# A fused layer of linear attention and routed experts: linear attention five units behind softmax attention instead of eight, with its second norm folded into weights and a scale

## The chip, the cores and the metric

The kernel runs on one core of a Trainium2 chip. The metric is the device time of one execution in microseconds (us), the lower the better; of several executions the median counts.

## The reference, cut to what matters

The input has 4 batches of 1024 tokens with 128 features. Two branches read the same layer-normalised input, and their outputs are multiplied.

```python
xn  = layernorm(x)
s   = linear_attention(xn)          # 16 heads of 8, segments of 32 tokens
g   = silu(softmax_block(xn))       # 16 heads of 8, then 8 experts, 2 per token
out = x + s * g

def linear_attention(x):
    xr = x * rsqrt(mean(x * x) + 1e-6) * norm_w          # the second norm
    q, k, v = xr @ Wq.T, xr @ Wk.T, xr @ Wv.T
    pq, pk = elu(q) + 1, elu(k) + 1
    att  = causal_linear_attention(pq, pk, v)            # sums over the tokens before
    gate = softmax over the segments' means and the current one, from x @ Wu.T
    return gate_current * (x + att @ Wo.T) + sum(gate_cached * (pq @ states))

def softmax_block(x):
    x = x + softmax_attention(layernorm(x)) @ w_o        # full, 1024 x 1024 scores a head
    h = layernorm(x); two experts a token by top_k(h @ gate_w)
    return x + sum(weight * (relu(h @ W1[e] + b1[e]) @ W2[e] + b2[e]))
```

## The kernel before

**Units.** Softmax attention is cut into 32 units: a unit is one pair of heads of one batch, so eight units make a batch (`UNITS`, `PAIRS = 8`). In a unit TensorE makes 8 x 2 x 2 score matmuls (`scores`, tile `qs,ks`), ScalarE takes their exponentials (`exps`, line 975, tile `ebuf`), and TensorE multiplies them with the values (`weigh`, `ebuf,vbuf`). For the unit after it the row maxima are made: TensorE makes the scores once more in another layout (`ks,qs`), ScalarE copies a half out with Relu (`DIFFER`, line 994, tile `diff`), and VectorE reduces (`MAXIMUM`, line 1294, `mtop`). A unit ends with `SUMMED`, the copy of the weighted sums to `ot`.

**Linear attention** is cut into 32 tiles of 128 tokens, eight a batch, named by their number v. A tile is a chain of some 19 stages over four engines: SCALED (VectorE multiplies the tile by its second norm's factor, `xsr`, line 1303), NORMED (TensorE transposes the plain tile and the scaled one, lines 1640 and 1641; ScalarE copies them to `xT` and, with `norm_w` as a scale, `xnT`, lines 1022 and 1023), PROJECTED (a matmul with three weights side by side, `wT,xnT`; ScalarE makes `qk_exp`, `qk_pos`, `v_t`, lines 1027 to 1030), PRODUCTS (GpSimd, `qk_min`, `pqk`, `pv`), PREFIX0 and PREFIX1 (`pv,tri` on TensorE, `prod` on VectorE), NUMERATOR (three additions of GpSimd over `prod`, lines 918 to 922), RETRIEVE and RETRIEVED (the same for `prodr` and `hret`), AVERAGED, DIVIDED, OUTPUT.

**Experts.** When a batch's eight units are done, its tokens are routed (stages SHIFT to BIAS2; VectorE does most, RANKS ends with `row_at`), scattered by GpSimd to DRAM rows sorted by expert (SCATTER, 16 indirect DMAs, line 851), and run through 23 expert tiles: ENTER transposes rows (`rows_in`, then ScalarE's `ht`, line 1003), HIDDEN multiplies by `W1` (ScalarE's `hid`, four Relu a tile, line 1011), EXPERT by `W2` (`rows_out`, line 1018). GATHER (16 indirect DMAs of GpSimd, line 862), COMBINE, SILU, DIVIDE, FINAL and STORE end a batch. In the last batch four of seven weight buffers lie in `ebuf`, which softmax attention no longer needs.

**Order.** `PLAN` is one list of all stages. It is sorted by numbers written out in tables: `SCORES_AT` and its like give the place of a stage in a unit, which is 8 long; `LINEAR_AT`, `ROUTE_AT`, `EXPERTS_AT` and `FINAL_AT` do it for the others, and `LAST_...` tables for the last batch. Each engine walks through `PLAN` and issues what is its own, in that order, with semaphores between the engines. Linear tile v stands at `8 * (v + PAIRS)`, so eight units behind the softmax unit of the same number. That leaves the last eight linear tiles, the routing and the experts of the last batch for the time after unit 31, called the tail here. The four spare PSUM banks go round in `PLAN`'s order (`Ring`), so a stage of TensorE also waits until the stage that had the bank before has been read.

Of the kernel before, what the change touches and what calls it, by code (L numbers as in the profile page):

```python
# [103 lines left out]
LINEAR_AT = ((SCALED, -3.73208), (NORMED, -1.79933), (PROJECTED, -0.04574), (PRODUCTS, 0.87703), (MEANS, 1.65644),
    (SEGMENTS, 3.72075), (WEIGHTS, 4.64815), (PREFIX0, 4.82835), (GATES, 6.00301), (PREFIX1, 5.16158), (NUMERATOR,
    6.03076), (STATES, 5.75666), (RETRIEVE0, 7.27610), (RETRIEVE1, 7.83667), (RETRIEVED, 9.66245), (TURN_Q,
    4.24118), (AVERAGED, 6.52106), (DIVIDED, 9.75886), (OUTPUT, 10.67884))

ROUTE_AT = ((SHIFT, 0, -2.62438), (TURN_ON, 0, 0.40819), (MIX, 0, 0.98296), (NORM2, 0, 1.11640), (NORM2, 1,
    1.59647), (NORM2, 2, 2.02997), (NORM2, 3, 2.79119), (NORM2, 4, 4.01936), (NORM2, 5, 4.63771), (NORM2, 6,  # L110
    4.96345), (NORM2, 7, 5.32851), (TURN_Z, 0, 6.07034), (LOGITS, 0, 6.74909), (TOP, 0, 7.22582), (TOP, 1, 8.60990),
# [1627 lines left out]
```

## Time and profile before

| | us |
|---|---|
| median of 3 timed runs | 1546.31 (1540.66 to 1547.85) |
| the profiled execution | 1529.95 |
| its span in the trace | 1528.2 |
| unit 0 to the end of unit 7 (`ot` at 307.5) | 307.5 |
| units 8 to 31 (`ot` at 1318.5) | 1011.0 |
| the tail | 209.7 |

The median lies 1.1% over the profiled execution. In the page, busy times of engines overlap each other, and a group's mean is longer than the distance from one of its matmuls to the next, since matmuls are pipelined. The stretches below are bounded by the copies to `ot`, one at the end of each unit.

### The profile page before, as it was taken

What the parts mean: (1) busy time and instruction counts of PE and PEld (TensorE: products, weight loads), DVE (VectorE), ACT (ScalarE), POOL (GpSimd) and SP (SyncE); (2) the same over time, 40 slices, a digit from 0 to 9 for tenths busy, and PEclk for the clock granted to TensorE, in tenths of its full rate; (3) what the DMA queues carried; (4) which work ended last, traced back from release to release, by engine and by line L of the source; (5) the groups of instructions that cost most, each with busy time, mean ns of one, the idle gap of its engine ahead of it and who ended that gap; (6) DMA issues with size and microseconds to landing.
All of it is one profiled execution on the core that took longest, in us unless ns stands there. A gap on an engine that the chain in (4) does not pass through costs nothing.

```text
span 1528.2 us, 25577 instructions
## 1 busy us (share of the span) xinstructions
PE 1243.9 (81%) x7741; PEld 569.1 (37%) x7741; DVE 948.8 (62%) x3249; ACT 1022.8 (67%) x2145; POOL 553.5 (36%) x682
## 2 busy tenths in 40 slices
PE   3288878888899989977899989978899999757991
PEld 2011212133344444323344444323344444435770
DVE  7445665476567665588767665588555554695555
ACT  0288787975777878865777878865688888413540
POOL 4200203013423252544523252544522222757456
PEclk9589899996899999987999999987899999958995
DMA  2220112000224223200324223210332222115531
GB/s 78 88 69 14 42 42 89 14 14 11 90 82 128 84 89 109 74 28 12 103 80 127 86 77 117 71 31 10 101 87 83 79 81 64 44 40 154 170 95 40
DMA packets 136507, 110.68 MB, mean 72 GB/s; under 512 B 11011, under 2 KB 116404, under 8 KB 136372
## 3 DMA queue, kind: packets, MB, share of 16 engines
q1 hardware_dynamic: 130644, 99.08, 21.9%
q0 software_dynamic: 4096, 8.40, 1.8%
q10 hardware_dynamic: 1632, 1.57, 0.3%
q8 instruction: 64, 1.05, 0.3%
q14 instruction: 71, 0.58, 0.1%
HBM read 79.00 MB, written 29.62 MB: 71 GB/s over the span
## 4 chain that ended last, share of the span: by engine, by line
PE 51%; DVE 23%; ACT 9%; issue 7%; POOL 7%; DMA 2%; SPq 1%; DVEq 0%; POOLq 0%; ACTq 0%
PE psum L1497 47%; DVE diff L1294 7%; ACT ebuf L975 4%; POOL z_rows L851 4%; ACT diff L994 3%; DVE prod L1160 2%; DVE xh L1136 1%; POOL y_rows L862 1%; ACT hid L1011 1%; DVE prodr L1160 1%; PE psum L1586 1%; DVE acc L1483 1%; PE psum L1573 1%; DVE z L1420 1%; DMA qs<-mrows 1%
## 5 line engine op out<-in xcount | busy, mean ns | idle before, releaser
L975 ACT ACTIVATE ebuf<-psum 128x512 f32<-128x512 f32 x1024 | 553.0, 617 | 72.5 <-PE psum L1497 68.5
L1294 DVE CUSTOM_DVE_ANT_0 diff<-psum,diff 128x512 f32<-128x512 f32 x504 | 327.8, 688 | 285.2 <-PE psum L1497 155.6
L1497 PE MATMUL psum<-ks,qs 48*128 48x512 bf16 x1024 | 224.5, 419 | 126.0 <-DVE mtop L1294 51.6
L994 ACT ACTIVATE diff<-psum 128x1024 f32<-128x1024 f32 x252 | 261.0, 1036 | 73.7 <-PE psum L1497 56.3
L1497 PE MATMUL psum<-ebuf,vbuf 128*32 128x512 f32 x2048 | 300.5, 662 | 0.6
L1497 PE MATMUL psum<-qs,ks 51*128 51x512 bf16 x1024 | 250.2, 406 | 23.6 <-ACT ebuf L975 16.4
L1497 PEld LDWEIGHTS psum<-ks,qs 48*128 48x128 bf16 x1024 | 51.6, 94 | 363.3 <-issue 131.6
L871 POOL COPY vbuf<-v_all 128x64 f32<-128x64 f32 x64 | 13.1, 235 | 391.2 <-ACT ot L988 391.1
L918 POOL TENSOR_TENSOR prod<-prod 128x512 f32<-128x512 f32 x32 | 40.8, 1274 | 284.5 <-DVE prod L1160 284.4
L1011 ACT ACTIVATE hid<-psum,b_tile 128x128 f32<-128x128 f32 x368 | 104.8, 369 | 36.7 <-PE psum L1497 35.9
L1497 PEld LDWEIGHTS psum<-qs,ks 51*128 51x128 bf16 x1024 | 64.4, 95 | 174.2 <-ACT ebuf L975 119.1
L1497 PE MATMUL psum<-ht,w_buf 128*128 128x128 f32 x640 | 93.1, 290 | 6.4 <-ACT diff L994 2.0
L1497 PEld LDWEIGHTS psum<-ht,w_buf 128*128 128x128 f32 x640 | 79.9, 196 | 29.7 <-ACT v_t L1030 9.0
L1497 PE MATMUL psum<-pv,tri 128*128 128x288 f32 x256 | 83.1, 450 | 5.0 <-POOL pv L913 3.0
L851 POOL DMA_INDIRECT z_rows<-z,row_at x64 | 65.1, 1017 | 49.4 <-DVE row_at L1203 31.1
L1497 PE MATMUL psum<-w_buf,hid 128*128 128x128 f32 x640 | 79.8, 277 | 0.0
L862 POOL DMA_INDIRECT y_rows<-y_rows_dram,row_at x64 | 61.5, 961 | 43.3 <-issue 42.7
L1497 PEld LDWEIGHTS psum<-w_buf,hid 128*128 128x128 f32 x640 | 75.3, 192 | 2.9 <-issue 2.1
L1497 PEld LDWEIGHTS psum<-ebuf,vbuf 128*32 128x32 f32 x2048 | 41.6, 112 | 81.6 <-issue 61.1
L1160 DVE TENSOR_TENSOR prodr<-psum,pqk 128x512 f32<-128x512 f32 x64 | 44.0, 689 | 43.8 <-PE psum L1497 41.4
L910 POOL TENSOR_TENSOR pv<-pqk,v_t 128x1024 f32<-128x1024 f32 x32 | 64.4, 2011 | 2.5
L904 POOL TENSOR_SCALAR qk_min<-qk_exp 128x256 f32<-128x256 f32 x32 | 27.2, 850 | 84.4 <-ACT v_t L1030 84.3
(264 smaller groups left out, 1863.2 us busy)
## 6 DMA issues: line engine op xcount, KB each, us to landing
w_buf<-in_L_ffn_W_dram SPq DMA_DIRECT2D x160, 256.0 KB
qs<-qk_parts SPq DMA_DIRECT2D x64, 96.0 KB
ks<-qk_parts SPq DMA_DIRECT2D x64, 96.0 KB
ebuf<-in_L_ffn_W_dram SPq DMA_DIRECT2D x24, 256.0 KB, 3.5
...
```

The source lines that it names most:

```text
L851: pool.indirect_dma_start(out=z_dram[:, :], out_offset=bass.IndirectOffsetOnAxis(ap=row_at[:, b % 2, k, t:t + 1], axis=0), in_=z2[:, t, :] ...
L862: pool.indirect_dma_start(out=y_rows[:, k, t, :], out_offset=None, in_=y_dram[0:SLOTS * P, :], in_offset=bass.IndirectOffsetOnAxis(ap=row_ ...
L904: pool.tensor_scalar(qk_min[:, :], qk_exp[:, :], 1.0, None, ALU.min).then_inc(qkmin_ready, 1)
L910: pool.tensor_tensor(pv[:, :, 0:DK * DK].rearrange("p h (k v) -> p h k v", k=DK), keys.unsqueeze(3).broadcast_to([P, H, DK, DK]), vals.uns ...
L918: pool.tensor_tensor(s4[:, :, 0:4, :], s4[:, :, 0:4, :], s4[:, :, 4:8, :], ALU.add).then_inc(tree_step, 1)
L975: act.activation(ebuf[:, g % 2, 2 * half + hd, :], score[n % SCORE_BANKS][:, :], ACT.Exp, scale=ATT_SCALE).then_inc(exp_done, 1)
L994: act.activation(diff_of(i, j), bank[:, 0:2 * HALF].rearrange("p (a n) -> p a n", a=2), ACT.Relu)\
L1011: ins = act.activation(hid[i % HID_BUFS][:, c, :], bank[:, c * P:(c + 1) * P], ACT.Relu, bias=b1_tile[:, b % 2, n, c:c + 1])
L1136: ins = nc.vector.tensor_scalar(normed[:, t, :], source[:, t, :], mv[:, t, 0:1], r13[:, t:t + 1], ALU.subtract, ALU.mult)
L1160: return nc.vector.tensor_tensor(dst[:, h0 * 64:(h0 + 8) * 64].rearrange("p (h k v) -> p h k v", k=DK, v=DK), bank[:, 0:2 * HALF].rearrang ...
L1294: ins = nc.vector.tensor_tensor_reduce(more[:, hd, :], bank[:, hd * HALF:(hd + 1) * HALF], more[:, hd, :], 1.0, LOWEST, ALU.add, ALU.max, ...
L1497: return pe.matmul(dst, lhsT, rhs, start=first, stop=last, **kw)
```

## The change

**Linear attention starts earlier.** `LAG = 5` takes the place of `PAIRS` for linear tiles: tile v runs with unit v + 5. Tiles 0 to 2 come into units 5 to 7, and the tail keeps tiles 27 to 31.

**The second norm is folded in.** `norm_w` is multiplied into the three transposed weights once, at setup (SETUP 3 therefore comes first). The norm's factor `rms_all` is a factor for each token, so it becomes ScalarE's `scale` in the three activations of PROJECTED. SCALED, the second transpose and the copy to `xnT` are gone, in all 32 tiles.

**All tables have new numbers**, of which a few are shown.

```diff
+LAG = 5
-LINEAR_AT = ((SCALED, -3.73208), (NORMED, -1.79933), (PROJECTED, -0.04574), (PRODUCTS, 0.87703), (MEANS, 1.65644),
+LINEAR_AT = ((NORMED, -1.31536), (PROJECTED, -0.08377), (PRODUCTS, 2.46814), (MEANS, 1.48191), (SEGMENTS, 3.62258),
...
-    for j in range(4):
+    for j in (3, 0, 1, 2):
         yield (SETUP, 0, j)
...
-                yield 8 * (v + PAIRS if t < 0 else UNITS) + step, (stage, v, 0)
+                yield 8 * (v + LAG if t < 0 else UNITS) + step, (stage, v, 0)
...
                 elif stage == NORMED:
                     bank = job.take(act)
-                    act.activation(xT[:, :], bank[:, 0:P], ACT.Copy)
-                    act.activation(xnT[:, :], bank[:, P:2 * P], ACT.Copy, scale=nw_col).then_inc(freed["xT_ready"], 1)
+                    act.activation(xT[:, :], bank[:, 0:P], ACT.Copy).then_inc(freed["xT_ready"], 1)
                 elif stage == PROJECTED:
                     bank = job.take(act)
                     need(act, pv_ready, i)
-                    act.activation(qk_exp[:, :], bank[:, 0:2 * D], ACT.Exp)
-                    act.activation(qk_pos[:, :], bank[:, 0:2 * D], ACT.Relu)
+
+                    act.wait_ge(xh_ready, i // HT + 1)
+                    rms = rms_all[:, i:i + 1]
+                    act.activation(qk_exp[:, :], bank[:, 0:2 * D], ACT.Exp, scale=rms)
+                    act.activation(qk_pos[:, :], bank[:, 0:2 * D], ACT.Relu, scale=rms)
...
                     if j == 0:
-                        ins = nc.vector.tensor_copy(flat(wT[:, 0:3, :]), bank[:, 0:3 * P])
+
+                        dve.wait_ge(freed["bank_read"], 1)
+                        ins = nc.vector.tensor_scalar(flat(wT[:, 0:3, :]), bank[:, 0:3 * P], nw_col, None, ALU.mult)
...
-                elif stage == SCALED:
-                    nc.vector.tensor_scalar(xsr[:, :], xs_all[:, i // TILES % 3, i % TILES, :], rms_all[:, i:i + 1], None,
-                                            ALU.mult).then_inc(xs_ready, 1)
...
                 elif stage == NORMED:
-                    pe.wait_ge(xs_ready, i + 1)
-                    pe.transpose(bank[:, 0:P], xs_all[:, i // TILES % 3, i % TILES, :], ident[:, :])
-                    full(pe.transpose(bank[:, P:2 * P], xsr[:, :], ident[:, :]), stage)
+                    pe.wait_ge(xs_done, i // HT + 1)
+                    full(pe.transpose(bank[:, 0:P], xs_all[:, i // TILES % 3, i % TILES, :], ident[:, :]), stage)
```

What the new numbers do is seen where they reorder an engine. **TensorE near the end of the tail, before**; `ht` matmuls are HIDDEN, `hid` matmuls EXPERT, `ident,rows_in` ENTER, the others are of linear tiles 30 and 31:

```order
L1497 MATMUL psum<-ht0,ebuf 128x128 x4
L1497 MATMUL psum<-ebuf,hid3 128x128 x4
L1497 MATMUL psum<-ebuf,hid0 128x128 x4
L1497 MATMUL psum<-state,gT 128x4x64 x2
L1497 MATMUL psum<-ht0,w1_buf0 128x128 x4
L1586 MATMUL psum<-ident,rows_in2 128x128
L1497 MATMUL psum<-carry,pqT 128x144
L1497 MATMUL psum<-v_t,pqk 128x144
L1497 MATMUL psum<-wT,xnT 128x384
L1497 MATMUL psum<-ht1,w1_buf1 128x128 x4
L1497 MATMUL psum<-ebuf,hid1 128x128 x4
```

**TensorE at the same place after the change**:

```order
L1495 MATMUL psum<-ht0,ebuf 128x128 x4
L1584 MATMUL psum<-ident,rows_in0 128x128 x2
L1495 MATMUL psum<-ht1,ebuf 128x128 x4
L1495 MATMUL psum<-w2_buf2,hid1 128x128 x4
L1495 MATMUL psum<-ebuf,hid2 128x128 x4
L1495 MATMUL psum<-ht1,ebuf 128x128 x4
L1584 MATMUL psum<-ident,rows_in1 128x128 x2
L1495 MATMUL psum<-ht0,ebuf 128x128 x4
L1495 MATMUL psum<-ebuf,hid3 128x128 x4
L1495 MATMUL psum<-ebuf,hid0 128x128 x4
```

The last ten expert tiles have no linear matmul between them any more: ENTER of a pair of tiles is followed at once by the HIDDEN that reads what it transposed.

**GpSimd at the very end, before**: the 16 gathers of the last batch with two groups of linear tile 31 among and behind them:

```order
L862 DMA y_rows<-y_rows_dram,row_at 128x128 x4
L918 TENSOR_TENSOR prod<-prod 128x16x32
L920 TENSOR_TENSOR prod<-prod 128x16x16
L922 TENSOR_TENSOR num<-prod 128x128
L862 DMA y_rows<-y_rows_dram,row_at 128x128 x12
L918 TENSOR_TENSOR prodr<-prodr 128x16x32
L920 TENSOR_TENSOR prodr<-prodr 128x16x16
L922 TENSOR_TENSOR hret<-prodr 128x128
```

**GpSimd at the very end after the change**:

```order
L917 TENSOR_TENSOR prodr<-prodr 128x16x16
L919 TENSOR_TENSOR hret<-prodr 128x128
L859 DMA y_rows<-y_rows_dram,row_at 128x128 x16
L926 TENSOR_TENSOR sg_e<-acc,sg_e 128x512
L929 TENSOR_TENSOR sg_e<-sg_e,s_all 128x512
```

Tile 31 is done ahead of the gathers, which stand in one row.

**VectorE in unit 16, before**, between two maxima (`diff,mtop`), where batch 0's COMBINE (`acc`) and batch 1's second layernorm (`bn6_2`, `mv_2`, `rs_2`) meet:

```order
L1406 BN_STATS bn6_2<-x2 128x6 x8
L1314 COPY u_both<-psum 128x256
L1316 TENSOR_TENSOR um<-psum,u_both 128x128
L1319 TENSOR_REDUCE sc<-um 128x1
L1410 BN_AGGR mv_2<-bn6_2 128x2 x8
L1412 TENSOR_SCALAR var_2<-mv_2 128x8
L1085 TENSOR_SCALAR rtmp<-var_2 128x8
L1086 TENSOR_SCALAR rs_2<-rtmp 128x8
L1483 SCALAR_TENSOR_TENSOR acc<-y_rows,w_top,acc 128x128 x4
L1294 ISA diff,mtop<-psum,diff 128x512
```

**VectorE at the same place after the change**:

```order
L1481 SCALAR_TENSOR_TENSOR acc<-y_rows,w_top,acc 128x128 x4
L1312 COPY u_both<-psum 128x256
L1314 TENSOR_TENSOR um<-psum,u_both 128x128
L1317 TENSOR_REDUCE sc<-um 128x1
L1404 BN_STATS bn6_2<-x2 128x6 x4
L1481 SCALAR_TENSOR_TENSOR acc<-y_rows,w_top,acc 128x128 x4
L1408 BN_AGGR mv_2<-bn6_2 128x2 x8
L1410 TENSOR_SCALAR var_2<-mv_2 128x8
L1084 TENSOR_SCALAR rtmp<-var_2 128x8
L1085 TENSOR_SCALAR rs_2<-rtmp 128x8
L1488 TENSOR_SCALAR sg_e<-sg_e 128x128
L1489 RECIPROCAL sg_e<-sg_e 128x128
```

A second COMBINE and one DIVIDE (`sg_e`) have come in ahead of the same maximum; another DIVIDE and the start of TOP have left the unit further on.

## Rows read from the trace of the kernel before

**Rows 1.** The page: span, then busy tenths (PEclk: granted clock) in 40 slices.
```profile
span 1528.2 us, 25577 instructions
...
PE   3288878888899989977899989978899999757991
...
PEclk9589899996899999987999999987899999958995
```

**Rows 2.** Stretches of one unit (units 6, 7, 14, 15, 16, 17), busy us by engine.
```profile
core 0: us, PE busy (x) PEld busy (x) DVE busy (x) ACT busy (x) POOL busy (x), PEclk, DMA share, GB/s
...
253.30:281.00 27.70, 23.07 (x135) 5.16 (x133) 12.13 (x44) 24.37 (x42) 0.41 (x2) 0.94 0.18 60
281.00:307.50 26.50, 21.87 (x137) 5.20 (x133) 12.33 (x45) 24.75 (x44) 2.73 (x3) 1.00 0.07 20
...
573.00:612.10 39.10, 35.99 (x248) 17.56 (x246) 20.37 (x72) 32.97 (x73) 9.11 (x12) 1.00 0.36 108
612.10:647.20 35.10, 32.23 (x219) 13.90 (x217) 20.06 (x70) 30.31 (x64) 19.16 (x21) 1.00 0.23 64
647.20:694.80 47.60, 36.26 (x225) 14.75 (x223) 41.79 (x145) 29.45 (x55) 16.76 (x21) 0.89 0.12 35
...
694.80:744.70 49.90, 39.40 (x208) 15.24 (x204) 40.59 (x138) 28.64 (x54) 28.93 (x31) 0.79 0.23 71
```

**Rows 3.** The same columns for three stretches of the tail.
```profile
1318.50:1390.00 71.50, 38.49 (x187) 27.39 (x187) 57.61 (x188) 9.24 (x27) 48.59 (x51) 0.66 0.27 80
1390.00:1490.00 100.00, 91.20 (x646) 73.98 (x646) 52.36 (x162) 48.64 (x171) 55.07 (x63) 0.97 0.44 124
1490.00:1528.20 38.20, 3.88 (x12) 1.83 (x12) 20.92 (x45) 1.83 (x5) 25.61 (x26) 0.52 0.14 40
```

**Rows 4.** Chain of waits in the tail's expert stretch: start us, us, what.
```profile
1454.75 1.14 ACT hid L1011 x4
...
1456.17 0.61 ACT ht L1003
...
1479.50 2.93 PE psum L1497 x24
```

**Rows 5.** The same chain at the very end.
```profile
1492.06 1.27 POOL prod L918
...
1493.40 0.73 POOL prod L920
...
1494.19 0.45 POOL num L922
...
1516.14 4.52 issue
```

**Rows 6.** Groups of TensorE from 1390 to 1490 us: busy us, mean ns, idle before.
```profile
L1497 PE MATMUL psum<-pv,tri 128*128 128x288 f32 x48 | 14.0, 418 | 1.4 <-POOL pv L913 0.7 <-DVE prodz L1168 0.7
...
L1586 PE MATMUL psum<-ident,rows_in 128*128 128x128 f32 x23 | 4.8, 288 | 0.2 <-DVE prodz L1168 0.2
```

**Rows 7.** Groups of the whole span, the same columns.
```profile
L1491 DVE RECIPROCAL sg_e<-sg_e 128x128 f32<-128x128 f32 x32 | 30.5, 953 | 1.1
...
L1483 DVE SCALAR_TENSOR_TENSOR acc<-y_rows,w_top,acc 128x128 f32<-128x128 f32 x64 | 26.8, 459 | 4.7 <-DMA y_rows<-y_rows_dram,row_at 4.0
...
L1303 DVE TENSOR_SCALAR xsr<-xs_all,rms_all 128x128 f32<-128x128 f32 x32 | 12.9, 403 | 0.4 <-DVE rtmp L1075 0.2
...
L1641 PE MATMUL psum<-ident,xsr 128*128 128x128 f32 x32 | 8.9, 277 | 0.0
```

**Rows 8.** Two copies by tile: duration ns min/median/max, first and last start.
```profile
L1023 ACT ACTIVATE xnT<-psum,cols x32: 356/361/395, 305.0 to 1472.8; 128x128 f32<-128x128 f32 x32
...
L1045 ACT ACTIVATE linT<-psum x32: 272/277/315, 362.3 to 1497.6; 128x128 f32<-128x128 f32 x32
```

**Rows 9.** Two stretches of half clock in units 16 and 17, columns as in rows 2.
```profile
665.70:675.90 10.20, 8.15 (x33) 1.72 (x34) 9.54 (x38) 6.02 (x12) 0.00 (x0) 0.50 0.00 0
...
706.70:727.10 20.40, 18.23 (x71) 7.56 (x72) 17.20 (x58) 8.31 (x16) 7.96 (x8) 0.50 0.06 24
```

More of the change, by code:

```diff
@@ L60 @@
     "scores", "weigh", "summed", "sums", "differ", "maximum", "split", "turn", "load_pair", "load_rows", "values")
-(SCALED, NORMED, PROJECTED, PRODUCTS, MEANS, SEGMENTS, WEIGHTS, GATES, PREFIX0, PREFIX1, STATES, RETRIEVE0, RETRIEVE1,
+(NORMED, PROJECTED, PRODUCTS, MEANS, SEGMENTS, WEIGHTS, GATES, PREFIX0, PREFIX1, STATES, RETRIEVE0, RETRIEVE1,
  NUMERATOR, RETRIEVED, TURN_Q, AVERAGED, DIVIDED, OUTPUT) = (
-    "scaled", "normed", "projected", "products", "means", "segments", "weights", "gates", "prefix0", "prefix1",
+    "normed", "projected", "products", "means", "segments", "weights", "gates", "prefix0", "prefix1",
     "states", "retrieve0", "retrieve1", "numerator", "retrieved", "turn_q", "averaged", "divided", "output")
@@ L102 @@
-SUMMED_AT = 7.64700
-SUMS_AT = 7.98957
-LINEAR_AT = ((SCALED, -3.73208), (NORMED, -1.79933), (PROJECTED, -0.04574), (PRODUCTS, 0.87703), (MEANS, 1.65644),
[L105 to L111, printed above, removed]
-    (RANKS, 0, 10.33444), (OWNERS, 0, 12.44419), (SCATTER, 0, 12.51235), (SCATTER, 1, 12.57183), (SCATTER, 2,
-    12.99374), (SCATTER, 3, 13.96566), (PICK, 0, 13.98024), (TURN_EW, 0, 14.84519), (BIAS2, 0, 17.97708))
@@ L168 @@
[L168 to L171 removed]
+SCORES_AT = ((-0.35552, -0.23910), (-0.04074, 0.96714), (1.08288, 1.82572), (2.97674, 3.59148), (4.32342, 4.58383),
+    (4.86998, 5.11476), (5.42778, 5.98888), (6.50791, 6.92688))
@@ new lines @@
+ROUTE_AT = ((SHIFT, 0, -2.77728), (TURN_ON, 0, 0.38256), (MIX, 0, 1.01939), (NORM2, 0, 1.09233), (NORM2, 1,
+    1.63326), (NORM2, 2, 2.24124), (NORM2, 3, 3.19216), (NORM2, 4, 3.55537), (NORM2, 5, 3.57202), (NORM2, 6,
+    4.81923), (NORM2, 7, 5.34307), (TURN_Z, 0, 6.22958), (LOGITS, 0, 6.57466), (TOP, 0, 7.51269), (TOP, 1, 8.20422),
+    (RANKS, 0, 10.56797), (OWNERS, 0, 11.63022), (SCATTER, 0, 11.65984), (SCATTER, 1, 12.37647), (SCATTER, 2,
+    12.42409), (SCATTER, 3, 12.57095), (PICK, 0, 12.84983), (TURN_EW, 0, 13.56084), (BIAS2, 0, 18.39378))
@@ new lines @@
+LAST_EXPERTS_AT = (16.62776, 17.26250, 17.95041, 17.99235, 19.23816, 19.24374, 22.52343, 23.35134, 23.81751,
[5 rows of a table added]
+LATE_GATHER_AT = (-2.36922, -0.27918, 3.66586, 3.98307, 4.54771, 5.49039, 7.26881, 9.34636)
+LATE_FINAL_AT = ((LOAD_FINAL, 0, -0.62265), (SILU, 0, 5.46332), (DIVIDE, 0, 5.64411), (DIVIDE, 1, 6.01860), (DIVIDE,
+    2, 8.69474), (DIVIDE, 3, 9.56709), (SILU, 1, 10.26287), (FINAL, 0, 10.35040), (DIVIDE, 4, 11.72082), (DIVIDE, 5,
+    11.98861), (DIVIDE, 6, 14.44364), (DIVIDE, 7, 14.81683), (STORE, 0, 17.34963), (FINAL, 1, 17.57855), (STORE, 1,
+    19.89448))
@@ L441, in program @@
         acc = sb("acc", [P, 2, TILES, D])
-        xsr = sb("xsr", [P, D])
         xT = sb("xT", [P, P])
-        xnT = sb("xnT", [P, P])
         qk_min = sb("qk_min", [P, 2 * D])
```

126 lines of the change are left out of this document (60 added, 66 removed), and 20 rows, old and new, of tables (EXPERTS_AT, LAST_EXPERTS_AT).

## The prediction

> **What bounds the kernel now.** I read the slices first, then the stretches unit by unit, then the chain of waits for the tail. The slices [rows 1] show a kernel with three regimes. In batch 0 TensorE is at 8 tenths; in batches 1 to 3 it is at 9 with dips where a batch is routed; in the tail it falls to 5 and 7, goes back to 9, and ends at 1. The stretches [rows 2] say what limits each. Units 6 and 7, with softmax attention alone, have ScalarE busy 24.4 and 24.8 of 27.7 and 26.5 us, so ScalarE sets their length and TensorE has 4.6 us to spare. Unit 14, with a linear tile and four expert tiles, has TensorE busy 36.0 of 39.1 us at full clock: TensorE-bound. Unit 16, where a batch is routed, has VectorE busy 41.8 of 47.6. In the tail [rows 3] the routing stretch is VectorE's (57.6 of 71.5) and the expert stretch TensorE's (91.2 of 100); the last 38 us are gathers and the final arithmetic.
>
> So a linear tile is dearest in the tail's expert stretch and cheapest in units 5 to 7. Three tiles move from the one to the other, and that is the change's main term.
>
> **Three linear tiles leave the expert stretch.** The 48 `pv,tri` matmuls there [rows 6] are eight a tile, so six linear tiles. A dense piece of 24 expert matmuls took 2.93 us [rows 4], 0.122 each; an expert tile has 16 of them, 1.95 us, and 23 tiles take 45 us. ENTER adds 4.8 [rows 6]. What is left of 91.2 is 41.4 us for six linear tiles, 6.9 each. In `PLAN` the new tail runs tiles 27 and 28 beside the routing, as 24 and 25 before, and 29 to 31 beside the experts, where 26 to 31 were. Three times 6.9 is 20.7 us less for TensorE, on the engine that bounds the stretch.
>
> Some of it comes back. The last ten expert tiles, five pairs, now stand alone. ENTER of a pair is followed at once by the HIDDEN that needs `ht`, and ScalarE does four `hid` (1.14) and `ht` (0.61) first [rows 4]; with ENTER's own 0.2 (4.8 by 23) taken off, TensorE waits some 1.5 us a pair, 7.5 in all. Before, linear matmuls filled this. Net 13. The clock is an open cost: TensorE is then busy some 3.9 us (two tiles) of 5.4, less densely than in any whole unit of the table, and in rows 9, where VectorE was busy nearly all the time and TensorE had less to do, the clock stood at half. The bounds are no half-rate at all, and all ten tiles at half rate: 10 x 1.95 = 19.5 more. I take 2, one short fall, since units 6 and 7, at 83% busy, had 0.94 and 1.00 granted [rows 2]. **Sum for the stretch: -11, from -20.7 to +6.**
>
> **The end.** GpSimd's NUMERATOR of tile 31 stood among the last gathers: 1.27 + 0.73 + 0.45 = 2.45 us [rows 5]. It moves ahead of them, and every gather behind it is on the chain: -2.5. RETRIEVED behind the gathers took as long, but after it GpSimd still waited 4.52 us for VectorE's divisions [rows 5], so its removal gives nothing. **-2.5.**
>
> **The tail's routing stretch.** Two SCALED go from VectorE (0.4 each [rows 7]); but RETRIEVED of tile 27 now stands between FINAL and the scatters on GpSimd, in the place where they wait for `row_at`, and can hold them 2.45 [rows 5]. I take 0, between -1 and +2.5.
>
> **Units 5 to 7 take the three tiles.** The low bound is by extrapolation: unit 14 has four expert tiles in 39.1 us, unit 15 two HIDDEN and three EXPERT, worth 2.5 tiles, in 35.1 [rows 2], so 2.67 a tile, and without any 35.1 - 6.7 = 28.4. Against 27.7 and 26.5 that is +1.3 a unit on average, 4 for three. The high bound is no overlap at all, 3 x 6.9 = 20.7. I take 6, near the low end, because its rows are whole units with the same softmax work; a seventh microsecond is for unit 8, where the end of tile 2 now runs too (before, unit 8 had the first tile). **+7, from 4 to 21.**
>
> **The fold.** In each of 32 tiles VectorE loses `xsr`, 0.403 us, TensorE a transpose of 0.277 [rows 7] that costs about 0.12 in a dense row [rows 4], ScalarE `xnT`, 0.361 [rows 8]. In some 15 units bound by TensorE I count 0.15 with its weights, 2.2 us; in nine routing units, bound by VectorE, 0.4, 3.6. For ScalarE: a copy with a scale by partition took 361 ns, one of the same shape without took 277 [rows 8], 84 for the operand. Three activations get such an operand, 0.25 us, so ScalarE gains 0.11 a tile and I count nothing. **-6, from 0 to -9** (where all 23 full units gain 0.4). The chain from SCALED to NORMED gets shorter, which no engine waits for here. Of the new waits, ScalarE's on `xh_ready` is for norms that were done more than a unit earlier in `PLAN`; what is queued behind it, softmax exponentials, is not delayed. The setup's new order costs VectorE one scaled copy for a plain one and a wait for `cols`, under 1 us; the change there is 0.
>
> The Trainium skill says against the fold, in "ScalarE: Activation LUTs", What ACT_TABLE_LOAD costs, that each operand given by partition adds about 93 ns to an activation. The trace agrees with its 84. By the page's figure the three scales would cost 0.28 us and ScalarE would still break even; the sum stays the same.
>
> **The new places.** Units 8 to 31 take 1011 us, and everything in them is reordered. No row prices that. In unit 16 VectorE gets a COMBINE (four `acc` of 0.459) and a DIVIDE (0.953 [rows 7] and a small addition) ahead of one maximum, and later loses a DIVIDE and TOP. Its sum hardly changes. I take 0, between -12 and +26 (second rival).
>
> Together: -11 - 2.5 + 0 + 7 - 6 + 0 = -12.5 us. The terms come from an execution of 1529.95 us; against the median of 1546.31 the differences are taken over as they are, since 1% of them is nothing. **1546.3 - 12.5 = 1533.8, so 1534.**
>
> **Rivals.** *The gain is used up (no change).* If the lone experts run at half clock, the stretch costs 17.5 more; if units 5 to 7 hide nothing, 14 more. Either gives 1548 to 1551. For the first speak the waits of 1.5 us a pair; against it units 6 and 7. The Trainium skill describes a kernel that TensorE's clock left and came back to because of short idle times between groups of matmuls ("TensorE: Matmul & The Clock Gate", A second HAM failure mode). In this trace the fall to half in units 16 and 17 agrees, the full clock of unit 7 does not.
>
> *Routing units get worse (slower).* The place is VectorE between two maxima in unit 16 (and 24). It gets 4 x 0.459 + 1.15 = 3 us ahead of a maximum for which TensorE waits with its banks; half-clock periods there lasted 10.2 and 20.4 us [rows 9]. If each wait grows by 3 and a period goes from 10 to 20 us, that is half of 10 more, so 8 a unit, 16 for two, and with 5 each in the units behind (17 and 25, where RANKS and the scatters hold GpSimd) 26: 1560. It ends on the slower side once the four units lose more than 20 us together, 5 each. Against it: VectorE's sum in those units hardly changes, and units 16 and 17 already contain such waits.
>
> *A larger gain.* No clock fall, waits hidden, units 5 to 7 at the low bound, and routing units that gain 12 in their new order: -13 - 2.5 + 4 - 9 - 12 = -32, 1514. This needs the tables to be better in the places I can't price.
>
> **How the numbers follow.** About 0.5%, 7.7 us, is what a measurement of this kernel can tell from no change. My forecast (-22 to -3) gets 0.46, and 0.40 of it lies beyond 7.7; the larger gain 0.16; the used-up gain 0.20; slower 0.18. Faster: 0.40 + 0.16 = 0.56; same: 0.06 + 0.20 = 0.26; slower: 0.18. The range reaches from the larger gain to just short of the slower rival's 1560, since that case also has milder outcomes: 1514 to 1558.
>
> **What would show it.** In the new trace: the last 24 expert matmuls, which began 161 us after unit 31's end (1479.5 [rows 4] less 1318.5 [rows 3]), begin about 150 us after it, with waits of TensorE for `ht` and at full clock; the last gathers stand without a gap; units 5 to 7 are 1 to 3 us longer and TensorE busier in them; unit 14 stays TensorE-bound and is about 0.2 us shorter; units 16 and 17 are as long as before. Wrong would be: half clock among the lone experts, units 5 to 7 over 32 us where they had 27, or units 16, 17, 24 and 25 that change by more than 3 us each in either direction.

## The result, and the profile after

| | before | after |
|---|---|---|
| median of the timed runs, us | 1543.49 (1536.56 to 1547.85, 4 runs) | 1571.50 (1567.25 to 1572.38, 4 runs) |
| ratio | 1 | 1.0189, 95% interval 1.0157 to 1.0220 |
| the profiled execution, its span | 1529.95, 1528.2 | 1571.06, 1569.3 |
| its mean granted clock | 0.899 | 0.880 |
| end of unit 7; units 8 to 31; tail | 307.5; 1011.0; 209.7 | 325.4; 1042.0; 201.9 |

The change makes the kernel 1.9% slower, 1571.5 us where 1534 were forecast, and outside the range. The two profiled executions differ by 41 us, more than the 28 of the medians, because that of before had a higher clock (0.899) than most executions of its kernel.

**A common clock.** That needs a correction, for the experiments too. 131 executions of the kernel before, run beside the experiments, took between 1526.6 and 1553.0 us. With two levels of the clock, 1.2 and 2.4 GHz, an execution spent 2 x (1 - mean clock) x time at half clock, and the times follow that (correlation 0.94): the slope is 0.31 us of time for a us at half clock, and 0.30 within the other kernels of the table below, taken together. So beside each ratio stands the time at a common clock: the mean over all executions of time less 0.30 x (us at half clock - 350). It is an estimate, good to 0.2 to 1.2 us by the scatter. It takes the slope as the same for all kernels (with 11 or more executions they have 0.24 to 0.35 singly, which is 2 us for a kernel as far from 350 as the changed one), and it takes out what a kernel does to its clock itself. The six sets of executions of before have 1542.7 to 1543.4 by it. By it before is 1543.0 and after 1560.7: 17.7 us are left at the same clock, some 10 more came with a lower one. Ratios are of undisturbed executions alone; medians and common-clock times are of all.

The page after, as in [rows 1]:
```profile
span 1569.3 us, 25407 instructions
...
PE   3288879888798999978799999978799998956870
...
PEclk9589799997899989977798989987799999955995
```
The seventh slice of TensorE, where units 5 and 6 now have linear tiles (235 to 275 us), went from 8 to 9; the last is idle. Stretches after (columns of [rows 2] and [rows 3]): units 6, 7, 14, 16, then the tail's routing, its experts, its end, and the lone experts alone:
```profile
260.70:293.20 32.50, 27.78 (x179) 9.42 (x177) 22.27 (x71) 27.20 (x52) 14.77 (x17) 1.00 0.26 85
293.20:325.40 32.20, 27.84 (x179) 9.43 (x177) 21.07 (x71) 27.26 (x52) 11.46 (x13) 1.00 0.05 16
599.40:638.20 38.80, 36.04 (x247) 17.30 (x245) 21.61 (x71) 33.20 (x73) 14.70 (x17) 1.00 0.43 135
674.30:729.10 54.80, 41.54 (x227) 16.83 (x225) 42.47 (x144) 29.32 (x55) 20.70 (x24) 0.77 0.12 33
1367.40:1443.70 76.30, 43.36 (x186) 30.58 (x186) 56.92 (x184) 9.02 (x24) 47.29 (x50) 0.60 0.25 73
1443.70:1530.10 86.40, 71.81 (x523) 60.77 (x523) 26.86 (x92) 43.41 (x143) 31.83 (x36) 0.96 0.48 138
1530.10:1569.30 39.20, 0.00 (x0) 0.00 (x0) 15.79 (x33) 1.26 (x2) 22.84 (x22) 0.54 0.20 53
1507.79:1527.25 19.46, 14.90 (x127) 14.28 (x128) 0.00 (x0) 10.42 (x34) 0.00 (x0) 1.00 0.48 132
```
Unit 7 has 27.84 - 21.87 = 6.0 us more of TensorE and is 5.7 us longer. What was added lies on top: 4.4 us stand idle, as 4.6 did before. Unit 14, bound by TensorE, is 0.3 us shorter. Unit 16 is 7.2 us longer, with 5.3 us more of TensorE and less than 1 more of VectorE; its clock was 0.77 where it had 0.89, so 25 us of it were at half clock instead of 10. In the tail TensorE has 71.8 us of expert work where it had 91.2.

The chain of waits among the lone experts, and at the end (start us, us, what), which answer to [rows 4] and [rows 5]:
```profile
1507.79 3.82 PE psum L1495 x32
1511.61 0.02 issue
1511.63 1.15 ACT hid L1008 x4
1512.79 0.55 issue
1513.33 3.82 PE psum L1495 x32
...
1524.32 2.93 PE psum L1495 x24
...
1550.90 0.94 POOL y_rows L859
1551.84 0.02 issue
1551.86 1.27 POOL sg_e L926
...
1555.82 5.95 issue
```
A pair takes 3.82 + 1.15 + 0.55 = 5.5 us, and at full clock (1.00 in the last stretch above). The gathers run to their end with no NUMERATOR between; 5.95 us of waiting for VectorE behind them are left.

**Where the rest went.** TensorE's rows with an idle time and its releaser, in units 9, 17 and 25 (start us, us, what, [idle before <- releaser]):
```profile
416.71 0.50 PE L1584 MATMUL psum<-ident,rows_in 128*128 128x128 f32 x2 [2.93 <-DMA rows_in<-z_rows]
423.31 0.39 PE L1495 MATMUL psum<-ks,qs 48*128 48x512 bf16 x2 [2.60 <-DMA ks<-kd_parts]
...
780.95 0.61 PE L1495 MATMUL psum<-ks,qs 48*128 48x512 bf16 x2 [5.09 <-DMA ks<-kd_parts]
...
1129.09 0.41 PE L1584 MATMUL psum<-ident,rows_in 128*128 128x128 f32 x2 [0.83 <-DMA rows_in<-z_rows]
...
1135.84 0.61 PE L1495 MATMUL psum<-ks,qs 48*128 48x512 bf16 x2 [4.28 <-DMA ks<-kd_parts]
```
The three for `ks` make 11.97 us. In the list of waits they are all but the first, which belongs to the start and was there before (us in total, times, longest):
```profile
PE psum L1495 <- DMA ks<-kd_parts: 36.1, 4, 24.1
```
`ks` and `qs` come with LOAD_PAIR, `rows_in` with LOAD_TILES, both issued by SyncE. Its row in unit 9, before and then after:
```profile
386.81 1.69 SPq L684 DMA_DIRECT2D qs<-qk_parts  x2
388.53 1.46 SPq L684 DMA_DIRECT2D ks<-qk_parts  x2
390.03 1.45 SPq L688 DMA_DIRECT2D ks<-kd_parts  x2
395.48 1.41 SPq L702 DMA_DIRECT2D rows_in<-z_rows  x3
```
```profile
414.39 1.41 SPq L699 DMA_DIRECT2D rows_in<-z_rows  x3
415.98 1.68 SPq L681 DMA_DIRECT2D qs<-qk_parts  x2
417.71 1.46 SPq L681 DMA_DIRECT2D ks<-qk_parts  x2
419.21 1.45 SPq L685 DMA_DIRECT2D ks<-kd_parts  x2
```
LOAD_TILES waits until all 16 scatters are in DRAM; SyncE's list of waits has 29.6 us for that in four waits, the longest 8.2. Before, the pair's six issues stood ahead of it. Now they stand behind: in unit 9 they are issued from 43.1 us on into the unit, where it was 34.6. LOAD_PAIR's own number hardly moved (4.771 to 4.742); it was passed. LOAD_TILES takes its step from the last SCATTER, which went from 13.97 to 12.57, in steps of a unit from 5.98 to 4.58. And the first ENTER, which reads `rows_in`, went ahead on TensorE, from 15.49 to 14.54.

### The profile page after: what moved, and what is told of

Same layout as the page of the kernel before. It is cut to its first block, busy times and chain, and to the rows that moved or that the text cites. A ratio compares the mean times of both kernels' runs of the same rounds, so it can differ in the third digit from the quotient of the medians.

```text
span 1569.3 us, 25407 instructions
## 1 busy us (share of the span) xinstructions
PE 1265.3 (81%) x7709; PEld 572.3 (36%) x7709; DVE 956.4 (61%) x3217; ACT 1028.2 (66%) x2113; POOL 553.2 (35%) x682
## 4 chain that ended last, share of the span: by engine, by line
PE 51%; DVE 23%; ACT 8%; issue 7%; POOL 7%; DMA 3%; SPq 2%; POOLq 0%; DVEq 0%; ACTq 0%
PE psum L1495 47%; DVE diff L1295 7%; POOL z_rows L848 4%; ACT ebuf L972 3%; ACT diff L991 3%; DVE prod L1159 2%; POOL y_rows L859 1%; PE psum L1571 1%; DMA ks<-kd_parts 1%; SPq L681 1%; DVE z L1418 1%; DVE acc L1481 1%; DVE prodr L1159 1%; DVE rs L1093 1%; PE psum L1584 1%
## 5 line engine op out<-in xcount | busy, mean ns | idle before, releaser
L1495 PE MATMUL psum<-ebuf,vbuf 128*32 128x512 f32 x2048 | 306.7, 675 | 0.4
L1495 PEld LDWEIGHTS psum<-qs,ks 51*128 51x128 bf16 x1024 | 61.2, 95 | 194.7 <-ACT ebuf L972 115.0
L1008 ACT ACTIVATE hid<-psum,b_tile 128x128 f32<-128x128 f32 x368 | 105.6, 376 | 32.1 <-PE psum L1495 31.3
L1495 PEld LDWEIGHTS psum<-ht,w_buf 128*128 128x128 f32 x640 | 79.5, 195 | 29.4 <-DVE on L1228 10.8
L848 POOL DMA_INDIRECT z_rows<-z,row_at x64 | 66.1, 1033 | 35.7 <-issue 18.4
L1495 PEld LDWEIGHTS psum<-pv,tri 128*128 128x128 f32 x256 | 45.8, 198 | 29.3 <-issue 16.3
```

Of the source, the lines that this page charges most:

```text
L848: pool.indirect_dma_start(out=z_dram[:, :], out_offset=bass.IndirectOffsetOnAxis(ap=row_at[:, b % 2, k, t:t + 1], axis=0), in_=z2[:, t, :] ...
L1008: ins = act.activation(hid[i % HID_BUFS][:, c, :], bank[:, c * P:(c + 1) * P], ACT.Relu, bias=b1_tile[:, b % 2, n, c:c + 1])
L1495: return pe.matmul(dst, lhsT, rhs, start=first, stop=last, **kw)
```

## The experiments

| kernel | median us (runs) | ratio to before, 95% | at a common clock |
|---|---|---|---|
| before | | 1 | 1543.0 |
| fold_only | 1548.9 (12) | 1.0054 (1.0024 to 1.0084) | 1544.6 |
| fold_no_scale | 1540.7 (12) | 0.9970 (0.9947 to 0.9994) | 1543.3 |
| fold_keep_transpose | 1552.0 (12) | 1.0036 (1.0008 to 1.0064) | 1545.2 |
| fold_weights | 1548.3 (12) | 1.0029 (1.0002 to 1.0055) | 1543.9 |
| lag_old_places | 1550.0 (12) | 1.0065 (1.0034 to 1.0096) | 1550.2 |
| after | 1571.5 (4) | 1.0189 (1.0157 to 1.0220) | 1560.7 |
| after_enter_late | 1575.0 (6) | 1.0206 (1.0168 to 1.0243) | 1561.1 |
| after_vector16 | 1566.3 (6) | 1.0122 (1.0080 to 1.0164) | 1559.9 |
| after_vector_enter | 1569.2 (6) | 1.0169 (1.0140 to 1.0198) | 1561.2 |
| after_pair_early | 1560.2 (11) | 1.0061 (1.0016 to 1.0106) | 1554.0 |
| after_two_moves | 1560.0 (6) | 1.0121 (1.0085 to 1.0158) | 1555.3 |
| after_three_moves | 1548.9 (12) | 1.0036 (1.0012 to 1.0060) | 1550.1 |
| after_pair_enter | 1546.7 (12) | 0.9992 (0.9960 to 1.0024) | 1548.8 |
| after_four_moves | 1569.7 (6) | 1.0189 (1.0158 to 1.0221) | 1566.7 |
| moves_no_fold | 1547.6 (12) | 1.0048 (1.0015 to 1.0080) | 1553.9 |
| moves_no_fold_late | 1545.2 (12) | 1.0025 (0.9994 to 1.0056) | 1552.5 |
| pair_enter_no_fold | 1547.4 (12) | 1.0040 (1.0007 to 1.0073) | 1550.2 |

**The parts of the change.** The diffs are against the changed kernel here. The fold alone:
```diff
-LAG = 5
+LAG = 8
 (every table as before, without SCALED)
```


> The fold alone: linear tiles eight units behind and every stage at its place of before, but SCALED, the second transpose and the copy to xnT are gone and the norm lies in the weights and in ScalarE's scale. Theory of the places (the 28 us of the change come from the new order of stages, mostly in units 16, 17, 24, 25 and their like): the fold gains a little, 1537 to 1542 us against a before of 1543. Rival, the fold costs (three activations with an operand by partition, and PROJECTED's chain): 1550 or more. My prediction's term was -6.

+0.54% by the ratios, near the rival's 1550; at a common clock the cost is 1.6 us. It does not gain. The same kernel with three operands fewer:
```diff
-    act.activation(qk_exp[:, :], bank[:, 0:2 * D], ACT.Exp, scale=rms)
+    act.activation(qk_exp[:, :], bank[:, 0:2 * D], ACT.Exp)
 (and so for qk_pos and v_t)
```


> The fold alone, but the three activations of PROJECTED have no scale: the second norm's factor is left out of the computation. Theory of the clock: the 84 ns of an operand lie on ScalarE beside other work, so nothing changes, 1547 to 1551. Rival, the operands lie on the chain from PROJECTED to PRODUCTS: 32 x 0.25 = 8 us less, 1539 to 1542.

A row by tile (duration ns min/median/max), before, with the fold, and with it but without the scales:
```profile
L1027 ACT ACTIVATE qk_exp<-psum x32: 383/430/433, 311.0 to 1479.3; 128x256 f32<-128x256 f32 x32
```
```profile
L1027 ACT ACTIVATE qk_exp<-psum,rms_all x32: 474/507/509, 315.0 to 1496.9; 128x256 f32<-128x256 f32 x32
```
```profile
L1027 ACT ACTIVATE qk_exp<-psum x32: 384/425/428, 316.4 to 1488.2; 128x256 f32<-128x256 f32 x32
```
An operand costs some 80 ns here (507 - 430 = 77, 507 - 425 = 82). Against the fold alone 0.84% are gained by the ratios, about 13 us. At a common clock only 1.3 of them are left (1544.6 to 1543.3); the rest came with a clock of 0.889 in the mean where the fold had 0.883. Whether the operands cause that is not settled, as the next runs show. And against before, the fold without its scales is worth 0.3% by the ratios, at a common clock nothing: the removed SCALED, transposes and copies had been hidden. One rival for the clock, that TensorE lost activity with the transposes, gets them back:
```diff
-    full(pe.transpose(bank[:, 0:P], xs_all[...], ident[:, :]), stage)
+    pe.transpose(bank[:, 0:P], xs_all[...], ident[:, :])
+    full(pe.transpose(bank[:, P:2 * P], xs_all[...], ident[:, :]), stage)
```


> The fold alone (as in the run before), with a second transpose of 128 x 128 put back for each linear tile, whose result nobody reads: TensorE does again what it did before. The fold alone was 6 us slower than the kernel before (1548.9 against 1543.0) and its granted clock lower (0.882 against 0.886). Theory of the clock: TensorE has a little less to do, so short waits in units 11, 13, 19 and 21 now drop its clock; with the transpose back the clock returns to 0.886 and 1543 to 1545 us come out, although an instruction is added. Rival, ScalarE's operands by partition cost the 6 us: 1549 to 1553.

The clock stayed at 0.881, so that rival falls. Half of the fold, from before:
```diff
-    act.activation(xT[:, :], bank[:, 0:P], ACT.Copy)
-    act.activation(xnT[:, :], bank[:, P:2 * P], ACT.Copy, scale=nw_col).then_inc(freed["xT_ready"], 1)
+    act.activation(xboth[:, :], bank[:, 0:2 * P], ACT.Copy).then_inc(freed["xT_ready"], 1)
 (SETUP in the order 3, 0, 1, 2, with nw_col in the weights; SCALED stays)
```


> The kernel before with half of the fold: norm_w goes into the weights at setup, but the norm's factor stays in VectorE's SCALED and the second transpose, so ScalarE's three activations keep no operand and its two copies of 128 columns become one of 256. LAG 8 and the places of before. Theory (the operands on ScalarE are what the fold cost): as fast as before or a little faster, 1536 to 1545 us, ratio 0.994 to 1.001. Rival (it was the order of SETUP, or norm_w in the weights): 1548 to 1553 us, ratio 1.003 to 1.006, as with the fold alone.

1.0029, between the two, and its clock was low too (0.883) with no operand in it. So the operands are not shown to pull the clock down. The lag, with the fold, and tables of before (tiles 24 to 26 in units 29 to 31, the tail's five at the places of its first five):
```diff
+OLD_LAST_AT = ...
+LAST_LINEAR_AT = tuple(tuple((stage, step - 8 * (3 - t)) for stage, step in LINEAR_AT) for t in range(3)) + OLD_LAST_AT[0:5]
```


> The fold and the lag of five, but every stage at its place of before: tiles 24 to 26 run in units 29 to 31 as the tiles before them do, and the tail's five tiles stand where the first five of eight stood. Theory of the places: units 5 to 7 grow by 10 to 14 us in sum (the changed kernel's trace has 13.9), the tail shrinks by 8 to 15, units 8 to 31 are as in the fold alone, so 1536 to 1546. Rival, the lag costs (linear tiles of another batch beside the routing): units 8, 9, 16, 17, 24, 25 grow as in the changed kernel, by 20 to 25 us, so 1560 to 1570.

Neutral against the fold by the ratios, 5.6 us slower at a common clock, and the stretches show both halves. Units 5 to 7 were 33.4, 27.7 and 29.4 us with the fold and are 41.7, 33.9 and 32.1: +17.2. The tail behind unit 31 went from 208.6 to 195.2: -13.4. (The 208.6 and 195.2 are counted from the end of the copy to `ot`, 0.6 us behind the bound used above.)

Two runs mixed tables. The first has the changed units' tables (`SCORES_AT` to `LINEAR_AT`) with the routing and experts of before, the second the changed kernel with three tables of before:
```diff
-ROUTE_AT = ...
+ROUTE_AT = (as before)
 (and so EXPERTS_AT and FINAL_AT)
```


> The kernel with fold, lag and old places, and then only the tables of the stages inside a unit (scores, weighing, maxima, pair, sums and linear attention) new; routing, experts, norms and final stages stand at their places of before. If the order inside a unit costs, units 6 and 7 are 32 us as in the changed kernel and 1560 or more comes out. If it is the routing, final and norm stages that cost, it is within 5 us of the kernel with old places.

> The changed kernel with the tables of routing, experts and final stages (all batches but the last) as before. Theory: COMBINE and DIVIDE ahead of a maximum in units 16 and 24 and RANKS to scatters in 17 and 25 are what costs there; with the old tables the 18 us that units 8 to 10, 16 to 18 and 24 to 26 lost go away, 1550 to 1556. Rival, the order inside a unit or the lag does it: 1565 to 1572.

1.0497 (1.0419 to 1.0574) and 1.0582 (1.0500 to 1.0664), far worse than either kernel. Tables made for each other can't be judged one at a time; nothing follows for the change.

**Single numbers.** So the next runs move one number each.
```diff
-PAIR_AT = ((LOAD_PAIR, 4.74180), ...
+PAIR_AT = ((LOAD_PAIR, 4.50000), ...
```


> The changed kernel with one number changed: LOAD_PAIR at 4.50 of a unit instead of 4.74, so that in units 9, 17 and 25 it stands ahead of LOAD_TILES on SyncE's queue. Theory of the queue: there LOAD_TILES waits for all 16 scatters, the pair's rows behind it come late, and the first DIFFER of the next pair waits for them, 2.6, 5.1 and 4.3 us in the trace, followed by half clock; without that 1555 to 1560 against the changed kernel's 1571.5. Rival, these waits are covered or only move on: 1568 to 1572.

6.7 us at a common clock, about 1.3% by the ratios. TensorE's waits for `ks` are gone, but in unit 9 another stands in their place, and shorter ones in units 17 (1.11 us) and 25:
```profile
424.44 0.66 PE L1584 MATMUL psum<-ident,rows_in 128*128 128x128 f32 x2 [5.28 <-DMA rows_in<-z_rows]
...
1118.24 0.66 PE L1584 MATMUL psum<-ident,rows_in 128*128 128x128 f32 x2 [2.45 <-DMA rows_in<-z_rows]
```
VectorE's places, the second rival of the prediction undone:
```diff
-EXPERTS_AT = (... 65.47762, 65.67166, 70.58959)
+EXPERTS_AT = (... 65.47762, 66.90000, 70.58959)
-FINAL_AT = ... (DIVIDE, 0, 2.63256)
+FINAL_AT = ... (DIVIDE, 0, 2.80000)
```


> The changed kernel with two numbers changed: in units 16 and 24 the third COMBINE and the first DIVIDE stand behind the maximum that they were put ahead of. My rival of the prediction says that this maximum makes TensorE wait (6.1 us in the trace of unit 16, 4.7 before) and drops its clock, 8 us a unit: 1555 to 1560. If the sum of VectorE's work in the unit decides and not its order, the wait comes back at the next maximum: 1569 to 1573.

0.7% by the ratios, but 0.8 us at a common clock: mostly clock. In unit 16 VectorE begins that maximum 18.4 us behind unit 15's end, as before, where it was 21.6 after the change, and the unit takes 55.6 us all the same. Both together:

> The changed kernel with both of the moves tried singly: the pair's load on SyncE ahead of the tile loads (step 4.50), and the last pair of COMBINEs behind, and the first DIVIDE ahead of, the maxima of units 16 and 24 as before. Theory (two separate waits, one in units 9, 17 and 25, one in units 16 and 24): the gains of 1.3% and 0.7% add up, 1535 to 1546 us, ratio 0.995 to 1.002 to the kernel before. Rival (both shorten the same stretch, since whatever is late in unit 16 only comes to be waited for in unit 17): no more than the larger of the two, 1552 to 1562 us, ratio 1.004 to 1.010.

As the rival had it, 1560 us and no gain over the pair's load alone (1555.3 against 1554.0). Then a third number, alone and with the two:
```diff
-EXPERTS_AT = (14.53678, ...
+EXPERTS_AT = (15.48971, ...
```


> The changed kernel with one number of before: the first ENTER of a batch at step 15.49 instead of 14.54. Theory (TensorE, in order, stands 2.93 and 0.83 us for its rows in units 9 and 25, and the maxima behind it come late): 4 to 8 us below the changed kernel, ratio 1.013 to 1.017 to the kernel before. Rival (the wait is only passed on to the next one, the pair's load of 2.60 us in the same unit and 5.09 in unit 17): within 3 us of the changed kernel, ratio 1.017 to 1.021.

> The kernel with the two moves (pair's load, VectorE's places of units 16 and 24) and the first ENTER of a batch at step 15.49. Theory (with the pair's load early, the ENTER is what units 9, 17 and 25 stand for; the four moves cut the time up to the last unit's end by 16 us, of which some 13 are at the same clock): 1548 to 1555 us, ratio 1.003 to 1.008. Rival (that cut was the clock of one execution): 1557 to 1562 us, ratio 1.010 to 1.014.

Alone it does nothing, as its rival said (1561.1 against 1560.7). The waits for the rows are gone (2.93 us in unit 9), and TensorE stands for `ks` instead, longer than in the changed kernel in units 9 and 25:
```profile
424.47 0.61 PE L1495 MATMUL psum<-ks,qs 48*128 48x512 bf16 x2 [5.02 <-DMA ks<-kd_parts]
...
785.71 0.61 PE L1495 MATMUL psum<-ks,qs 48*128 48x512 bf16 x2 [4.45 <-DMA ks<-kd_parts]
...
1139.90 0.61 PE L1495 MATMUL psum<-ks,qs 48*128 48x512 bf16 x2 [5.05 <-DMA ks<-kd_parts]
```
With the pair's load early it is worth 5.2 us more (1555.3 to 1550.1). Units 9, 17 and 25, as stretches, with the three moves:
```profile
375.30:421.50 46.20, 37.58 (x204) 14.41 (x205) 32.67 (x128) 28.19 (x54) 25.80 (x28) 0.82 0.25 77
720.20:767.50 47.30, 39.90 (x204) 14.90 (x202) 38.23 (x138) 28.70 (x55) 29.14 (x31) 0.75 0.26 81
1064.60:1111.00 46.40, 40.20 (x205) 14.35 (x205) 37.61 (x123) 29.10 (x55) 29.14 (x31) 0.74 0.25 78
```
They were 52.7, 54.4 and 52.3 us after, and are now shorter than before. The two other pairs:

> The changed kernel with the pair's load at step 4.50 and the first ENTER at 15.49, VectorE's new places left as the change has them. Theory (units 9, 17 and 25 stand in a row for the ENTER's rows and for the pair's rows, so that each hides the other, and VectorE's places in units 16 and 24 are a small thing): as the three moves, 1546 to 1553 us, ratio 1.002 to 1.007. Rival (VectorE's places are needed too): 1556 to 1562 us, ratio 1.009 to 1.013.

> The changed kernel with VectorE's places of units 16 and 24 and the first ENTER at 15.49, the pair's load left behind the tile loads. Theory (the pair's load still holds units 9, 17 and 25): 1563 to 1570 us, ratio 1.011 to 1.017, as with VectorE's places alone. Rival (any two of the three do it): 1546 to 1555 us, ratio 1.002 to 1.008.

Two numbers are the whole of what the new places cost. With the pair's load at 4.50 and ENTER at 15.49, all else as the change has it, the ratio is 0.9992, level with before; at a common clock the kernel is 11.9 us below after and still 5.8 above before, which leaves the price of the fold and the lag. VectorE's places with ENTER give nothing (1561.2). In units 9, 17 and 25 TensorE waits 15.9 us for `rows_in` and `ks` after the change, 14.5 with ENTER late, 8.8 with the pair's load early, and not at all with both. This answers the question for the places: each of the two waits alone was enough to stop TensorE until the scatters were in, so undoing one gave back only a part, or nothing.

**Against the tail's routing.** Four moves, with tile 27's RETRIEVED, tile 28's PRODUCTS and FINAL of batch 2 behind the scatters:
```diff
-(RETRIEVED, 10.60043), ... (DIVIDED, 9.11327), (OUTPUT, 10.81542)
+(RETRIEVED, 12.82000), ... (DIVIDED, 12.81900), (OUTPUT, 12.83000)
-(PROJECTED, 9.59103), (PRODUCTS, 9.71321), (MEANS, 10.28994), (SEGMENTS, 10.97401), (WEIGHTS, 12.86101), (PREFIX0, 11.15794)
+(PROJECTED, 12.84000), (PRODUCTS, 12.85000), (MEANS, 12.86000), (SEGMENTS, 12.87000), (WEIGHTS, 12.88500), (PREFIX0, 12.88000)
-(FINAL, 0, 10.35040)
+(FINAL, 0, 12.83500)
```


> The kernel with two moves, and two more: the first ENTER of a batch at its old step (15.49), and in the tail FINAL of batch 2, tile 27's RETRIEVED and tile 28's PRODUCTS behind the scatters in GpSimd's row. Theory (these are the rest of what the new places cost: 5 us of the tail's routing, and PE's waits of 2.93 and 0.83 us for rows_in in units 9 and 25): 5 to 9 us below the kernel with two moves, ratio 0.992 to 0.999 to before. Rival (what is taken ahead of the scatters comes back behind them, since the first expert tiles wait for the tile loads and the linear tiles moved stand beside them): within 3 us of the kernel with two moves.

The scatters began 47.0 us behind unit 31 (here and below from the end of its copy to `ot`) instead of 51.5, the first `hid` at 102.7 instead of 81.0. This was my mistake: tile 28's stages now waited behind 21 us of scatters, and TensorE for them (waits: us in total, times, longest):
```profile
PE psum L1494 <- DVE u_both L1311: 25.5, 1, 25.5
```
**All together, with the factor on VectorE again.** First with the two moves (pair's load and VectorE's places), then with ENTER at 15.49 and FINAL behind the scatters too, then with pair's load and ENTER alone:
```diff
+LINEAR_AT = ((SCALED, -3.21536), (NORMED, -1.31536), ...
 (SCALED 2.6 steps ahead of NORMED in LAST_LINEAR_AT; the rest as in fold_weights)
```


> The kernel with two moves, with the norm's factor back on VectorE (SCALED 1.9 to 2.6 steps ahead of NORMED, the second transpose, one copy of 256 columns, norm_w in the weights). Theory (the operands on ScalarE cost 0.84% wherever the stages stand): 8 to 14 us below the kernel with two moves, ratio 0.987 to 0.996 to before, the fastest of all. Rival (in the new places VectorE is the one that is late, so 32 more operations of 0.4 us on it cost as much as the operands did): within 5 us of the kernel with two moves.

> The kernel with the two moves and the norm's factor on VectorE, with the first ENTER at 15.49 and, in the tail, FINAL of batch 2 (3.9 us of GpSimd) behind the scatters. Theory (both take time off the path): 4 to 10 us below the same kernel without them, 1538 to 1544 us, ratio 0.997 to 1.001: level with the kernel before, not clearly ahead of it, as the lag takes in units 5 to 7 what it gives in the tail. Rival (neither is on the path): 1545 to 1550 us, ratio 1.002 to 1.007.

> The changed kernel with the pair's load at step 4.50 and the first ENTER at 15.49, and the norm's factor on VectorE again (SCALED, second transpose, one copy of 256 columns, norm_w in the weights). Theory (ScalarE's operands cost 0.7 to 0.8% wherever the stages stand, as they did with and without the new places): 6 to 12 us below the kernel with pair's load and ENTER alone, 1532 to 1541 us, ratio 0.991 to 0.997, ahead of both kernels. Rival (with the waits gone ScalarE's operands are covered, or the 32 added operations on VectorE cost as much): ratio 0.997 to 1.003, level with the kernel before.

None beats before. The first gains 0.73% on its like with the fold, but 1.4 us at a common clock; the last gains nothing on after_pair_enter (1550.2 against 1548.8), so a fixed price of the operands "wherever the stages stand" falls. In the second the scatters came 4.2 us earlier (47.6 against 51.8 behind unit 31) and the first `hid` 0.6 (80.7 against 81.3). GpSimd's FINAL now stood ahead of a linear tile's NUMERATOR, and TensorE, ahead of ENTER, waited for VectorE's division of what comes out of it:
```profile
1411.53 0.44 PE L1683 MATMUL psum<-ident,lin 128*128 128x128 f32 x1 [7.44 <-DVE lin L1380]
```

## Why the prediction was wrong

Terms of the sum, in us, beside what the runs measured at a common clock (the lag's halves by stretches of single executions):

| term | predicted | measured |
|---|---|---|
| fold | -6 (0 to -9) | +1.6 (fold_only less before) |
| expert stretch of the tail and its end | -11 - 2.5 | -13.4 (lag_old_places, whole tail); -8.0 - 3.7 after |
| routing in the tail | 0 (-1 to +2.5) | +5.2 until the scatters, +3.9 until the first `hid`, after |
| units 5 to 7 | +7 (4 to 21) | +17.2 (lag_old_places), +13.9 after |
| lag, together | -6.5 | +5.6 |
| new places | 0 (-12 to +26) | +10.5 (after less lag_old_places) |
| sum | -12.5 | +17.7 |

**The tail: the gain was about right, the routing term failed.** "Net 13" with a clock fall of 2 and the end's -2.5 make -13.5, and with places of before it is -13.4. That the two agree so closely is partly luck, since the fall of 2 did not come. In the changed kernel the whole tail went from 209.7 to 201.9, only 7.8 less, with some 105 us at half clock where before had 92. The expert stretch, from the first `hid` to the last `rows_out`, went from 87.4 to 79.4 us, less than the -11 (with places of before it is 10.4 shorter), and what follows from 44.6 to 40.9. The lone pairs take 5.5 us where 5.4 were worked out, wait about as long as I said (1.7 us for 1.5), and keep the full clock, so the rival of a half clock there did not come true. The Trainium skill, in "TensorE: Matmul & The Clock Gate", A second HAM failure mode, describes a clock lost to short idle times between groups of matmuls; in this stretch the trace does not agree, as the granted clock was 1.00.

The last 24 expert matmuls begin 156.9 us behind unit 31, counted as in the forecast, not 150. 3.9 of that is the routing stretch: the scatters start at 51.5 instead of 46.3, the first `hid` at 81.0 instead of 77.1. "I take 0, between -1 and +2.5" was outside its bound. GpSimd's row, from tile 25's and tile 28's PRODUCTS to the first scatter, before and then after:
```profile
1356.33 0.86 POOL L904 TENSOR_SCALAR qk_min<-qk_exp 128x256 f32<-128x256 f32 x1 [1.83 <-ACT v_t L1030]
...
1365.39 1.15 POOL L851 DMA_INDIRECT z_rows<-z,row_at  x1 [0.96 <-DVE row_at L1203]
```
```profile
1408.66 0.89 POOL L901 TENSOR_SCALAR qk_min<-qk_exp 128x256 f32<-128x256 f32 x1 [18.45 <-ACT v_t L1029]
...
1416.55 1.26 POOL L915 TENSOR_TENSOR prodr<-prodr 128x512 f32<-128x512 f32 x1
...
1419.49 2.18 POOL L848 DMA_INDIRECT z_rows<-z,row_at  x1 [0.17 <-issue]
```
RETRIEVED (`prodr`) was priced, and takes 2.8 us here, of which 1.0 was a wait for `row_at` before. What I had not priced is PRODUCTS: it stood in this row before too, as did FINAL behind it, but now begins 3.4 us later behind unit 31, when ScalarE's `v_t` comes. I put that down to PROJECTED, which makes `v_t` and went from step 8.34 to 9.59; no run moved it back. Taking FINAL away alone did not bring the time back.

**Units 5 to 7: the failed choice of an end.** "I take 6, near the low end, because its rows are whole units with the same softmax work." The measured value lies near the high end, "no overlap at all". The extrapolation took expert tiles off unit 15 at 2.67 us each; TensorE's busy time comes out right that way (32.23 - 2.5 x 1.95 = 27.4 against 27.84), the length does not. Where expert matmuls stand in the row, they fill TensorE's waits for maxima; units 6 and 7 have none, and their 4.4 us of waits stay beside the linear tile. This reading is from the stretches; no run tested it, so it stays open.

**The fold.** "ScalarE gains 0.11 a tile and I count nothing" was right on ScalarE's account and the rest was not: 2.2 us in TensorE-bound units and 3.6 in routing units were to be gained, and at a common clock the fold without scales gains nothing (1543.3 against 1543.0). The removed work was hidden in both. The scales cost about 1.3, twice the scatter of that difference, so three operands of 0.08 us in 32 tiles, some 8 us of ScalarE, were mostly hidden as well. The Trainium skill has about 93 ns for an operand ("ScalarE: Activation LUTs", What ACT_TABLE_LOAD costs). The traces have 77 to 84, somewhat less.

**The new places: the step that failed outright.** "VectorE's sum hardly changes. I take 0" looked at one engine. What waits for the scatters was not looked at, neither SyncE's queue nor the first ENTER on TensorE, and 11.9 us lay there, in two numbers. By the stretches of the profiled executions, less 0.30 us for each us at half clock (an estimate), the new places gain 2 us in units 5 to 7 and cost 3 in the tail and 8 in units 8 to 31, where the two numbers take off 12. Of the slower rival the sign came out, the mechanism did not: undoing VectorE's places changes 0.8 us. That its 1560 is the changed kernel's time at a common clock is luck, as the rival's sum was in part of longer half clock, which the common clock takes out. The units behind, 17 and 25, were the right ones, for another reason than "RANKS and the scatters hold GpSimd". Unit 16, at 54.8 us instead of 47.6, has 50.9 in fold_only already and 55.6 with VectorE's places undone. Its time at half clock did grow as the rival had it, from 10 to 25 us, but it is 21 in fold_only and some 24 with VectorE's places undone, so the order the rival named is not what decides it; what does stays open. Of the signs of being wrong, units 6 and 7 came out over 32 us, and units 16, 17 and 24 longer by 7.2, 4.5 and 5.9; unit 25 changed by 0.5.

The Trainium skill, in "DMA: Bandwidth & Descriptors", Issuing engines are not separate DMA queues, says that issuing on several engines only saves the time of initiating, usually small beside the transfer. Here the six issues of a pair (1.45 to 1.69 us for two, 4.6 in all) were not dear either; what cost 6.7 us was that they stood behind an issue which waited.

Of the 37.5 us between 1534 and 1571.5, 30.2 are the three terms (7.6 fold, 12.1 lag, 10.5 places). Some 11 are the lower clock of the changed kernel, and about 3 go the other way, since before was 1543.5 in the comparison and not 1546.3.
